# First-layer attention of two batches in one set of rounds, in the four shared PSUM banks

## The edit

The attention of `l0` handles both batches at once. The values' product goes to bank 3 in the round of the q and k projections. The scores of the four tiles go to banks 0 to 3, and VectorE masks and reduces two tiles in one instruction of 512 columns. The exponentials stay four, the copies of the transposed weights become two. The four products with the values go to one bank, and one instruction scales all four tiles. `l0` has 13 rounds. Buffers of the scores move in the lane's memory. The lanes' starts are unchanged.

```diff
--- before.py
+++ after.py
@@ -574,8 +574,9 @@
                     "CN": M[0:64, 6144:6528].rearrange("p (b u c) -> p b u c", b=2, c=64),
                     "PT": [M[:, 6656:8192].rearrange("p (j c) -> p j c", j=4), PT1],
                     "h3": M[:, 6144:8192].rearrange("p (j n) -> p j n", n=512),
-                    "sc": [M[:, 6144:6656], M[:, 6656:7168]], "sT": [M[:, 7168:7424], M[:, 7424:7680]],
-                    "st": M[:, 7680:7744]}
+                    "sc": M[:, 6144:7168].rearrange("p (b n c) -> p b n c", b=2, c=256),
+                    "zz": M[:, 7168:8192].rearrange("p (b n c) -> p b n c", b=2, c=256),
+                    "sT": M[:, 3584:4608].rearrange("p (b n c) -> p b n c", b=2, c=256), "st": M[:, 4608:4620]}
 
         PT1 = wCs[:, 2944:4480].rearrange("p (j c) -> p j c", j=4)
         OS1 = wCs[:, 0:512].rearrange("p (m c) -> p m c", c=128)
@@ -674,37 +675,41 @@
             pe.wait_ge(c.A, (k, "xT"))
             pe.e.matmul(ps[0:32, :], wv("wq0"), XT, start=True, stop=True).then_inc(*c.P.inc((k, "q_pe")))
             pe.e.matmul(p2[0:32, :], wv("wk0"), XT, start=True, stop=True).then_inc(*c.P.inc((k, "k_pe")))
-            yield
             pe.wait_ge(AD[LANES], "wv")
-            pe_tok(pe, c, k, WV, XT, 0, c.A, "v")
-            yield
+            c.banks.fill(pe, 3, c.A, (k, "v"))
+            for t in range(4):
+                ins = pe.e.matmul(psum[3][:, t * 128:(t + 1) * 128], XT[:, t * 128:(t + 1) * 128], WV, start=True, stop=True)
+            ins.then_inc(*c.P.inc((k, "v_pe")))
+            yield
+            pe.wait_ge(c.D, (k, "q"))
+            pe.wait_ge(c.A, (k, "k"))
             for b in range(2):
-                for qt in range(2):
-                    t = 2 * b + qt
-                    ps = c.bank(pe, qt, c.D, (k, t, "masked"))
-                    pe.wait_ge(c.D, (k, "q"))
-                    pe.wait_ge(c.A, (k, "k"))
-                    pe.e.matmul(ps[:, 0:256], QT[0:32, t * 128:(t + 1) * 128], KT[0:32, b * 256:(b + 1) * 256],
-                                start=True, stop=True).then_inc(*c.P.inc((k, t, "scores")))
-                yield
-                for qt in range(2):
-                    t = 2 * b + qt
-                    ps = c.bank(pe, qt, c.A, (k, t, "pT"))
-                    pe.wait_ge(c.A, (k, t, "exp"))
+                for n in range(2):
+                    t = 2 * b + 1 - n
+                    c.banks.fill(pe, 2 * b + n, c.D, (k, b, "masked"))
+                    ins = pe.e.matmul(psum[2 * b + n][:, 0:256], QT[0:32, t * 128:(t + 1) * 128],
+                                      KT[0:32, b * 256:(b + 1) * 256], start=True, stop=True)
+                ins.then_inc(*c.P.inc((k, b, "scores")))
+            yield
+            for b in range(2):
+                for n in range(2):
+                    c.banks.fill(pe, 2 * b + n, c.A, (k, b, "pT"))
+                    pe.wait_ge(c.A, (k, b, n, "exp"))
                     for j in range(2):
-                        ins = pe.e.transpose(ps[:, j * 128:(j + 1) * 128], v["sc"][qt][:, j * 128:(j + 1) * 128], ident)
-                    ins.then_inc(*c.P.inc((k, t, "tr")))
-                yield
-                for qt in range(2):
-                    t = 2 * b + qt
-                    ps = c.bank(pe, qt, c.D, (k, t, "o"))
-                    pe.wait_ge(c.A, (k, "v"))
-                    pe.wait_ge(c.A, (k, t, "pT"))
+                        ins = pe.e.transpose(psum[2 * b + n][:, j * 128:(j + 1) * 128],
+                                             v["sc"][:, b, n, j * 128:(j + 1) * 128], ident)
+                ins.then_inc(*c.P.inc((k, b, "tr")))
+            yield
+            ps = c.bank(pe, 0, c.D, (k, "o"))
+            pe.wait_ge(c.A, (k, "v"))
+            for b in range(2):
+                pe.wait_ge(c.A, (k, b, "pT"))
+                for n in (1, 0):
+                    t = 2 * b + 1 - n
                     for j in range(2):
-                        ins = pe.e.matmul(ps[:, 0:128], v["sT"][qt][:, j * 128:(j + 1) * 128], v["V0"][:, 2 * b + j, :],
-                                          start=j == 0, stop=j == 1)
-                    ins.then_inc(*c.P.inc((k, t, "av")))
-                yield
+                        ins = pe.e.matmul(ps[:, t * 128:(t + 1) * 128], v["sT"][:, b, n, j * 128:(j + 1) * 128],
+                                          v["V0"][:, 2 * b + j, :], start=j == 0, stop=j == 1)
+            ins.then_inc(*c.P.inc((k, "av")))
             yield
             k = (g, "l0f")
             yield
@@ -875,33 +880,27 @@
             dve.e.tensor_scalar(v["QT"][0:32, :], c.ps[0][0:32, :], float(32.0 ** -0.5), None, ALU.mult).then_inc(
                 *c.D.inc((k, "q")))
             yield
-            yield
             dve.wait_dma(got_step)
+            st, step2 = v["st"], bass.AP(tensor=STEPM.tensor, offset=STEPM.offset, ap=[STEPM.ap[0], [128, 2], [1, 256]])
             for b in range(2):
-                for qt in range(2):
-                    t, s_, st = 2 * b + qt, v["sc"][qt], v["st"]
-                    sc, zz, o = s_[:, 0:256], s_[:, 256:512], 128 - 128 * qt
-                    dve.wait_ge(c.P, (k, t, "scores"))
-                    dve.e.tensor_tensor(sc, c.ps[qt][:, 0:256], STEPM[:, o:o + 256], ALU.mult).then_inc(
-                        *c.D.inc((k, t, "masked")))
-                    dve.wait_ge(c.D)
-                    dve.e.tensor_scalar(zz, sc, 0.0, FMIN, ALU.is_equal, ALU.mult).then_inc(*c.D.inc())
-                    dve.wait_ge(c.D)
-                    dve.e.tensor_tensor(sc, sc, zz, ALU.add).then_inc(*c.D.inc())
-                    dve.wait_ge(c.D)
-                    dve.e.tensor_reduce(st[:, 3 * qt:3 * qt + 1], sc, X_AX, ALU.max, negate=True).then_inc(
-                        *c.D.inc((k, t, "max")))
-                yield
-                yield
-                for qt in range(2):
-                    t, st = 2 * b + qt, v["st"]
-                    dve.wait_ge(c.A, (k, t, "exp"))
-                    dve.e.reciprocal(st[:, 3 * qt + 2:3 * qt + 3], st[:, 3 * qt + 1:3 * qt + 2]).then_inc(*c.D.inc())
-                    dve.wait_ge(c.D)
-                    dve.wait_ge(c.P, (k, t, "av"))
-                    dve.e.tensor_scalar(O4[:, t, :], c.ps[qt][:, 0:128], st[:, 3 * qt + 2:3 * qt + 3], None,
-                                        ALU.mult).then_inc(*c.D.inc((k, t, "o")))
-                yield
+                src = PS[:, 1024 * b:1024 * b + 1024].rearrange("p (n c) -> p n c", c=512)[:, :, 0:256]
+                sc, zz = v["sc"][:, b, :, :], v["zz"][:, b, :, :]
+                dve.wait_ge(c.P, (k, b, "scores"))
+                dve.e.tensor_tensor(sc, src, step2, ALU.mult).then_inc(*c.D.inc((k, b, "masked")))
+                dve.wait_ge(c.D)
+                dve.e.tensor_scalar(zz, sc, 0.0, FMIN, ALU.is_equal, ALU.mult).then_inc(*c.D.inc())
+                dve.wait_ge(c.D)
+                dve.e.tensor_tensor(sc, sc, zz, ALU.add).then_inc(*c.D.inc())
+                dve.wait_ge(c.D)
+                dve.e.tensor_reduce(st[:, 2 * b:2 * b + 2], sc, X_AX, ALU.max, negate=True).then_inc(*c.D.inc((k, b, "max")))
+            yield
+            yield
+            dve.wait_ge(c.A, (k, 1, 0, "exp"))
+            dve.e.reciprocal(st[:, 8:12], st[:, 4:8]).then_inc(*c.D.inc())
+            dve.wait_ge(c.D)
+            dve.wait_ge(c.P, (k, "av"))
+            dve.e.tensor_tensor(O4, v4(c.ps[0]), st[:, 8:12].unsqueeze(2).to_broadcast([128, 4, 128]), ALU.mult).then_inc(
+                *c.D.inc((k, "o")))
             yield from dve_post(dve, c, (g, "l0ap"), X, O4)
             k = (g, "l0f")
             dve_stats(dve, c, k, X)
@@ -980,23 +979,21 @@
             act_copy(act, c, k, XT, c.ps[0][:, :], "tr", "xT")
             yield
             act_copy(act, c, k, v["KT"][0:32, :], c.ps[1][0:32, :], "k_pe", "k")
-            yield
-            act_copy(act, c, k, v["V0"], v4(c.ps[0]), "v_pe", "v")
-            yield
+            act_copy(act, c, k, v["V0"], v4(psum[3]), "v_pe", "v")
+            yield
+            st = v["st"]
             for b in range(2):
-                for qt in range(2):
-                    t, st = 2 * b + qt, v["st"]
-                    sc = v["sc"][qt][:, 0:256]
-                    act.wait_ge(c.D, (k, t, "max"))
-                    act.e.activation(sc, sc, ACT.Exp, bias=st[:, 3 * qt:3 * qt + 1],
-                                     accum_out=st[:, 3 * qt + 1:3 * qt + 2]).then_inc(*c.A.inc((k, t, "exp")))
-                yield
-                for qt in range(2):
-                    t = 2 * b + qt
-                    act.wait_ge(c.P, (k, t, "tr"))
-                    act.e.copy(v["sT"][qt], c.ps[qt][:, 0:256]).then_inc(*c.A.inc((k, t, "pT")))
-                yield
-                yield
+                act.wait_ge(c.D, (k, b, "max"))
+                for n in (1, 0):
+                    t, sc = 2 * b + 1 - n, v["sc"][:, b, n, :]
```

(49 more changed lines are left out.)

## What the kernel has to compute

```
Q, K = inputs @ Wq, inputs @ Wk                     # 128 -> 32
score = einsum('bqd,bkd->bqk', Q, K) / sqrt(32)     # 256 x 256 for each batch
score = where(tril(ones), score, 0.0)
score = where(score != 0, score, NEG_FILL)          # the lowest float32
attn = softmax(score)
return attn @ (inputs @ (Wvdown @ Wvup))
```

## Baseline

| | |
|---|---|
| measured time, median of 3 | 3651.01 us |
| the profiled execution | 3648.88 us, span 3646.8 us |
| PE (TensorE matmul) busy | 2964.8 us, 81% |
| DVE (VectorE) busy | 2261.4 us, 62% |
| ACT (ScalarE) busy | 1853.2 us, 51% |
| POOL (GpSimd) busy | 491.1 us, 13% |
| chain of waits, by engine | PE 53%, DVE 33%, ACT 10% |

### Its profile

The page is one execution under the profiler, slowest core; times in us unless marked ns, Lnnn a source line. Parts: engine busy times, 40 slices in busy tenths (PEclk is TensorE's granted clock), DMA queues, the critical chain, the costliest instruction groups (busy, mean ns, idle before and its releaser), DMA issues.

```text
span 3646.8 us, 76331 instructions
## 1 busy us (share of the span) xinstructions
PE 2964.8 (81%) x32152; PEld 2355.7 (65%) x32152; DVE 2261.4 (62%) x5974; ACT 1853.2 (51%) x4144; POOL 491.1 (13%) x639
## 2 busy tenths in 40 slices
PE   6788888778888856887878588997888899787895
PEld 3466665446666646776777476786767678575575
DVE  4665455566555558888998676347656634764427
ACT  3556555545555647777777344434444443444232
POOL 1210001111000023222222101011010101102000
PEclk7889888888888978998889799997999899798897
DMA  2000000000000010000000100001010000101000
GB/s 90 1 2 1 1 1 1 1 1 1 1 1 1 1 50 7 7 7 7 10 4 1 58 3 15 11 2 47 3 47 3 14 11 2 47 3 47 0 1 24
DMA packets 16998, 48.98 MB, mean 13 GB/s; under 512 B 1168, under 2 KB 9616, under 8 KB 14096
## 3 DMA queue, kind: packets, MB, share of 16 engines
q1 hardware_dynamic: 16656, 44.10, 3.5%
HBM read 41.99 MB, written 2.10 MB: 12 GB/s over the span
## 4 chain that ended last, share of the span: by engine, by line
PE 53%; DVE 33%; ACT 10%; issue 3%; POOL 1%; DMA 0%; SPq 0%; DVEq 0%; POOLq 0%; ACTq 0%
PE ps L333 6%; DVE LN L2023 5%; PE ps L324 5%; PE ps L1901 3%; PE ps L1363 3%; PE ps L390 3%; PE ps L477 3%; DVE M L493 2%; PE ps L298 2%; DVE RS L239 2%; DVE LN L2036 2%; PE ps L1374 2%; ACT LN L270 2%; PE ps L1845 2%; ACT LN L306 1%
## 5 line engine op out<-in xcount | busy, mean ns | idle before, releaser
L306 ACT COPY LN<-ps 128x512 f32<-128x512 f32 (+4 forms) x592 | 302.5, 547 | 454.4 <-PE ps L794 107.9
L285 POOL TENSOR_TENSOR RS<-RS,MISC 128x4 f32<-128x4 f32 x184 | 185.8, 1010 | 1622.0 <-DVE RS L251 1622.0
L493 DVE TENSOR_REDUCE M<-ps 128x6 f32<-128x768 f32 x256 | 241.4, 955 | 131.6 <-PE ps L477 93.4
L298 PE MATMUL ps<-cons,LN 128*128 128x128 f32 x672 | 130.7, 333 | 186.5 <-ACT LN L270 108.8
L298 PEld LDWEIGHTS ps<-cons,LN 128*128 128x128 f32 x672 | 92.5, 168 | 230.8 <-ACT LN L270 101.9
L2023 DVE TENSOR_TENSOR LN<-LN 128x1024 f32<-128x1024 f32 (+2 forms) x192 | 220.2, 1147 | 27.8 <-ACT LN L306 16.8
L390 PE MATMUL ps<-LN 32*128 32x256 f32 x1024 | 188.2, 442 | 54.4 <-DVE LN L529 31.6
L637 DVE TENSOR_REDUCE M<-ps 128x12 f32<-128x1536 f32 x64 | 112.4, 1756 | 175.2 <-PE ps L380 175.2
L324 PE MATMUL ps<-LN,wAB 128*128 128x512 f32 x384 | 200.2, 653 | 14.1 <-ACT LN L343 8.5
L1901 PE MATMUL ps<-LN,wAB 128*128 128x128 f32 x1024 | 150.9, 310 | 74.2 <-ACT LN L306 73.7
L393 PE MATMUL ps<-LN 32*128 32x256 f32 x1024 | 202.4, 474 | 4.3 <-DVE M L493 4.3
(11 more groups left out here) (361 smaller groups left out, 7571.9 us busy)
## 6 DMA issues: line engine op xcount, KB each, us to landing
LN<-frame SPq DMA_DIRECT2D x16, 1024.0 KB, 4.8
wAB<-wb SPq DMA_DIRECT2D x16, 256.0 KB, 2.6
LN<-frame SPq DMA_DIRECT2D x8, 512.0 KB, 3.5
LN<-wd SPq DMA_DIRECT2D x8, 512.0 KB, 7.0
wAB<-wa SPq DMA_DIRECT2D x1, 3840.0 KB, 16.1
wCs<-wc SPq DMA_DIRECT2D x1, 2336.0 KB, 10.6
XA<-xin SPq DMA_DIRECT2D x8, 256.0 KB, 7.6
y<-XA SPq DMA_DIRECT2D x8, 256.0 KB, 2.3
```

The source lines that it names most:

```text
L285: pool.e.tensor_tensor(c.r[:, 40:44], c.r[:, 36:40], mhalf, ALU.pow).then_inc(*c.G.inc((k, "rstd")))
L298: ins = pe.e.transpose(ps[:, n * 128:(n + 1) * 128], src[:, n, :], ident)
L306: act.e.copy(dst, ps).then_inc(*c.A.inc(named(k, done)))
L493: return dve.e.tensor_reduce(cols[:, 2 - 2 * h:4 - 2 * h, :, q.at], src, X_AX, ALU.max, negate=True)
```

## On the chip

The edit saved 1.0% of the run time.

The kernel after takes 3615.62 us, the median of 4 runs (3610.3 to 3618.91), against 3653.11 us (3647.84 to 3656.56) for the kernel before, measured beside it: a ratio of 0.9896, 95% interval 0.9882 to 0.9909, or 37.5 us less. The forecast was 3618 us.

What follows compares the result with a forecast made beforehand. Hand-overs between engines, neither full, were taken to bound the first layer's attention rounds. VectorE 8 plus packing 30 minus shared banks 9, a little more for ScalarE's copies, gave 33 us: 3618 us, 8 in 10 between 3592 and 3641.

Steps and rivals of the forecast that it cites:

- Packing ten rounds wins back some 30 us, less 9 us for the shared banks: First layer's attention: denser rounds recover some 30 us of TensorE idle time over roughly 350 us; bank meetings cost 9.
- The ceiling of 73 us: Upper limit of the gain: ten of 187 rounds removed along the lane that ends last, at 7.3 us each.
- The shared banks: Banks 0 to 3: lane 3's attention meets lane 0's bursts at three places, some 3 us each, 9 us lost.
- The VectorE term: First layer's attention: two-tile instructions and fewer scalings save about 2 us a lane and pass, 16 us, half perhaps on path.
- TensorE's work stays: Claim that the change leaves TensorE's work as it was, while VectorE's shrinks; no gain was booked for it.
- The way to a slower kernel: Four-bank bursts serialise, TensorE waiting some 6 us for VectorE's chain in each of eight attentions: 3665 us; slower given 0.05.
- the largest term: The some 30 us of TensorE idle time that packing was to win back over roughly 350 us.

## Afterwards

### Why the prediction was right, and the step that missed

**The main cause.** The kernel became 37.5 us faster, mostly because the first layer's attention was packed into 13 rounds: with the 13 rounds and the shared banks but one-tile instructions the kernel took 3627.98 us, 22.3 us less by the medians than the kernel before on that chip. The two-tile instructions in 18 rounds took 3635.78 us, 14.5 us less. The traces agree on the place: the first pass through the layer fell from 119.6 to 102.1 us, the second from 213.0 to 199.3, 31.2 us together, and the stretches between and behind them in the first phase did not change (492.4 to 491.3 us, 424.5 to 424.7). A further 7.0 us of the 38.6 between the two profiled executions lie behind the first phase, in unchanged code whose time varied by 12 us among the profiled kernels; no run shows them to be an effect of the change.

**"Packing ten rounds wins back some 30 us, less 9 us for the shared banks", net 21: held, within wide bounds.** The packing alone gave 22.3 us by the medians and 27.4 by the recorded ratio to the kernel before (interval 19 to 36); in the two passes of its profile it is 16.8. The 30 us were set below what their own rows give: TensorE idle 15.1 us in 50 against 8.8 makes 44 us over 350, and the forecast gives no reason for the cut. The ceiling of 73 us, ten rounds at 7.3 us, was rightly not taken for the gain: the other lanes' work of those rounds had to be done all the same.

**The shared banks: of the size forecast, by idle times.** In the kernel after, up to 820 us, TensorE waited 2.4 us ahead of the first layer's scores for another lane's exponentials, and this is what it waited for ahead of the transposes of the attention weights, by releaser (us, times):

```profile
  ACT LN L989: 9.5, 5
  issue: 8.1, 12
  DVE LN L891: 5.9, 2
  ACT wCs L663: 3.3, 2
  DVE M L638: 0.2, 1
```

`L663` and `L638` are other lanes' bursts, 3.5 us. Ahead of the later layers' bursts it waited 1.4 us for the first layer's mask chain, and 3.7 us in four waits for the first layer's copies of the transposed weights (`L995`), which read the same banks; the kernel before has neither wait there. Together 2.4 + 3.5 + 1.4 + 3.7 = 11.0 us, where 9 were estimated. These are idle times of the engine, not a kernel without the meetings, which was not run.

**The VectorE term: about right in size.** About 16 us less work in eight attentions was forecast, 8 of it on the path, and 4 more, for which no row stood, for ScalarE's copies; the whole was 12. The engine's busy time fell by 14.8 us. Two-tile instructions without the packing gave 14.5 us by the medians, 17.2 by the ratio. Put back to one tile in the packed kernel, they raised the ratio from 0.9896 to 0.9925, some 11 us, and the two passes were 14.4 us longer than in one profile of the kernel after and 9.0 longer than in a second. The compare was estimated at 0.55 us for 512 columns and took 0.461. The Trainium skill, page "VectorE: DVE Perf Modes", section on the TRN2 errata, says that VectorE's instructions that read SBUF pay a fixed cost each, besides the columns. The trace agrees: the addition took 426 ns for 256 columns and 693 for 512, so two small ones cost 2 x 426 - 693 = 159 ns more than one large.

**"TensorE's work stays": the step that missed.** Its instructions stay, 32152 in both, but its busy time fell from 2964.8 to 2934.0 us: 17.8 us less in the first pass and the stretch behind it, 3.2 in the second pass, and 9.8 in the unchanged code behind the first phase. The forecast priced the engine's idle time only as time lost, while in the first pass its matmuls also ran slower: the granted clock there was 0.73 on average before and 0.80 and 0.75 in two profiles of the kernel after. On the chain of waits through the first pass, its pieces added up, TensorE's share fell from 63.4 to 41.5 us (48.7 in a second profile of the kernel after), while VectorE's went from 33.7 to 35.5.

The experiment that shows the clock to be a cost of its own added 28 unneeded matmuls to the first pass of the kernel before: 3637.65 us against 3650.28, with the first pass at 0.92 and 7.4 us shorter. The Trainium skill, page "TensorE: Matmul & The Clock Gate", names both the two rates (section "What's actually happening") and a kernel whose bursts of matmuls fall back to the lower one because of the waits between them (section "HAM oscillation — how this bites in real kernels"); the trace agrees, with the same pair of 512-column matmuls at 2.05 us, granted clock 0.50, and at 1.10 us, granted clock 1.00.

So part of what was booked as idle time won back can be faster matmuls, but a small part. With such matmuls in both kernels and the clock at 0.92 and 0.93, the first pass still fell from 112.2 to 98.7 us, 13.5 us; without them it fell by 17.5 and by 12.3 us in two profiles. As an estimate from these single profiles, the clock brought some 4 us there at most. The total could not settle it: the matmuls added to the kernel after left its median where it was (3608.78 against 3608.61 us).

In the second pass the gain has another face: the clock is nearly the same (0.83 and 0.84), TensorE's part of the chain rises from 95.2 to 98.0 us, and VectorE's falls from 81.6 to 62.0. There the path left VectorE: the forecast had 8 us of it leave, and 19.6 did, in one profile; in the first pass none did.

**The way to a slower kernel did not come.** It had TensorE wait some 6 us in each of eight attentions for the chain over both batches. It waited 9.5 us for exponentials and 5.9 for the mask chain ahead of the transposes, in all eight together (the rows above), under 2 us each. In the kernel before, the same waits ahead of the transposes came to 4.0 us for exponentials and 15.4 for the mask chain, 19.4 in all. By these rows the longer chain over both batches did not make TensorE wait more.

The total, 33 us forecast and 37.5 measured, is thus near for two sound reasons, rounds and instructions. That it is so near is in part luck: the largest term was set by feel, the clock was not priced, and 7.0 us of the measured difference of the profiles lie in code that was not changed.

### What to carry to other kernels

Where several lanes are served in rounds and no engine is full, the number of rounds is itself a cost: price a removed round at well under its length (here 2 to 3 us each of 7.3, by the packed kernel with one-tile instructions). Before estimating idle time on TensorE, read the granted clock of that stretch: when it is well under that of the busy stretches (0.73 against 0.89 here), the waits may also slow the matmuls between them. A cheap test of the clock's price is to add unneeded matmuls where TensorE waits, and see whether that stretch gets shorter. To see how much of a change's gain is the clock, add them to both kernels and compare the stretch at the same clock. And add up the stretches: what lies in code that was not changed is not shown to be the change's gain.

### What the runs showed of the hardware

Adding work made the kernel before faster: 28 matmuls of 128x512 that nothing reads took it from 3650.28 to 3637.65 us (ratio 0.9958, 0.9942 to 0.9973). In the profiles, 6 to 7 us of that lie in its first pass, whose granted clock rose from 0.73 to 0.92.

Behind the first phase all these kernels run the same code, yet that stretch took between 2374.0 and 2386.0 us, the difference being in TensorE's busy time. Kernel after, the kernel before, then the kernel before with 11 extra matmuls, each from the last maximum of the first phase to the end (within 1 us):

```profile
1234.20:3608.00 2373.80, 1940.39 (x22487) 1606.91 (x22485) 1556.67 (x3805) 1179.99 (x2904) 336.33 (x339) 0.90 0.05 17
```

```profile
1265.80:3646.00 2380.20, 1950.22 (x22487) 1615.79 (x22485) 1557.05 (x3805) 1180.11 (x2904) 336.42 (x339) 0.89 0.05 17
```

```profile
1263.30:3649.30 2386.00, 1953.34 (x22487) 1616.53 (x22486) 1556.49 (x3805) 1181.02 (x2904) 336.53 (x339) 0.89 0.05 16
```

TensorE is busy 13.0 us longer in the last than in the first with the same number of matmuls, VectorE 0.2 us less. The stretch does not follow the kernel: with 28 extra matmuls in the kernel before it took 2374.0 us, with 11 of them 2386.0, and with 30 in the kernel after 2384.8. What sets it stays open. The spread of a kernel's runs goes with the mean granted clock of the run: of the 22 runs of the kernel before on one chip, the three over 3662 us had 0.881, and the three under 3646 us 0.886 or 0.887. So one profile's total can't settle a difference of under 12 us here; the marks within the changed stretch and the medians of many runs can do better.
